# Two graph-attention layers: where layer 0's statistics, turns and normalized rows stand between two batches

### Which function is being tuned?

```python
def attention(h, adj, W, a_src, a_dst):          # per head
    f = h @ W.T                                  # features, 2048 x 256 (+ b in layer 1)
    e = leaky_relu((f @ a_src)[:, None] + (f @ a_dst)[None, :], 0.2)
    return softmax(where(adj == 0, -1e9, e), -1) @ f

h = maximum(layernorm(x), 0.0)
x = x + attention(h, adj, W0, a0_src, a0_dst)    # layer 0, one head
h = maximum(layernorm(x), 0.0)
x = x + attention(h, adj, W1, a1_src, a1_dst)    # layer 1, four heads of 64
```

### What was edited?

In the features part of an "AB" phase, VectorE takes layer 0's statistics of blocks 2 and 3 after layer 1's maxima and after the shifted scores, instead of after layer 1's third block and after the first quarter's products; layer 1's mean is taken between the first quarter's third and fourth steps. TensorE turns layer 0's first block before layer 1's last features, and its second one before the turn of the maxima; layer 1's mean follows layer 0's first features. ScalarE normalizes layer 0's second block before it copies the first turned one. In a batch's last chunk ScalarE normalizes the next features part's first two blocks before it waits for and copies layer 0's sums.

```diff
@@ -579,12 +579,13 @@
                             norm(ph, 0, 0)
                 if kind == "A":
                     norm(ph, 0, 0)
+                if kind != "B":
+                    norm(ph, 0, 1)
                 if kind == "B":
                     exps(ph, 1)
                     move_rows(kind, ph, 1)
                     return
                 move_yt(ph, 0, 0)
-                norm(ph, 0, 1)
                 if both:
                     exps(ph, 1)
                 for t in range(NC):
@@ -656,13 +657,13 @@
                         move_rows(kind, ph, 0)
                     elif e[0] == "EA":
 
+                        if c == NC - 1:
+                            norm(ph + 1, 1, 0)
+                            norm(ph + 1, 1, 1)
                         act.wait_ge(S["tile_free"], NJ * n + (RING + NJ))
                         act.wait_ge(S["x1_ready"], n + 1)
                         nc.scalar.activation(numA[:, :, :], accA[:, :, 0:F + 1], ACT.Copy)\
                             .then_inc(S["a_moved"], 1)
-                        if c == NC - 1:
-                            norm(ph + 1, 1, 0)
-                            norm(ph + 1, 1, 1)
                     elif e[0] == "T":
                         move_yt(ph + 1, 1, 0)
                     elif e[0] == "EB":
@@ -776,24 +777,27 @@
                                                     WT[L][:, kc, :], start=kc == 0, stop=kc == KC - 1)
                         last.then_inc(S["feat_done"], 1)
 
+                both = kind == "AB"
                 if kind != "A":
                     for t in range(NC):
                         if t + 1 < NC:
                             turn_y(ph, 1, t + 1)
+                        elif both:
+                            turn_y(ph, 0, 0)
                         feats(1, t)
                 if kind == "B":
                     turn_max(kind, ph, 1)
                     mean(kind, ph, 1)
                     turn_rows(kind, ph, 1)
                     return
-                both = kind == "AB"
-                turn_y(ph, 0, 0)
+                if kind == "A":
+                    turn_y(ph, 0, 0)
+                turn_y(ph, 0, 1)
                 if both:
                     turn_max(kind, ph, 1)
-                turn_y(ph, 0, 1)
+                feats(0, 0)
                 if both:
                     mean(kind, ph, 1)
-                feats(0, 0)
                 for t in range(1, NC):
                     if t + 1 < NC:
                         turn_y(ph, 0, t + 1)
@@ -1000,16 +1004,20 @@
                 else:
                     for t in range(NC):
                         move_features(t)
-                        if both and t < NC - 1:
+                        if both and t < 2:
                             statistics0(t)
                     maxima(kind, ph, 1)
+                    if both:
+                        statistics0(2)
                     shifted(kind, ph, 1)
+                    if both:
+                        statistics0(3)
                     enlarge(ph)
-                    make_parts(ph, 0)
-                    mean(kind, ph, 1)
+                    for step in range(5):
+                        part_step(ph, 0, step)
+                        if step == 2:
+                            mean(kind, ph, 1)
                     for t in range(1, NC - 1 if both else NC):
-                        if both and t == 1:
-                            statistics0(NC - 1)
                         make_parts(ph, t)
                 if kind == "A":
                     maxima(kind, ph, 0)
```

### Where does the old version spend its time?

The page is one execution under the profiler, slowest core; times in us unless marked ns, Lnnn a source line. Parts: engine busy times, 40 slices in busy tenths (PEclk is TensorE's granted clock), DMA queues, the critical chain, the costliest instruction groups (busy, mean ns, idle before and its releaser), DMA issues. The chain is left out here.

```text
span 2422.1 us, 56231 instructions
## 1 busy us (share of the span) xinstructions
PE 2222.6 (92%) x22198; PEld 1993.3 (82%) x22198; DVE 1910.4 (79%) x3342; ACT 1573.6 (65%) x3162; POOL 1000.9 (41%) x1293
## 2 busy tenths in 40 slices
PE   5998999989999899989999899998999989995776
PEld 4776899869998799978999699986999779994766
DVE  1456988779886898868887798867988689877997
ACT  3105767767776777758667676776776677673665
POOL 2111345524554155432554244451555425441555
PEclk9998999999999999999999999999999999998998
DMA  7671254323553244422444224432444224201010
GB/s 133 82 89 23 35 77 75 54 62 54 86 80 51 33 79 80 63 57 35 82 76 57 58 36 81 80 54 52 72 83 67 48 39 72 55 19 27 32 37 23
DMA packets 196583, 145.14 MB, mean 60 GB/s; under 512 B 142944, under 2 KB 144096, under 8 KB 196320
## 3 DMA queue, kind: packets, MB, share of 16 engines
q1 hardware_dynamic: 177888, 107.98, 18.7%
q0 software_dynamic: 18432, 33.56, 16.5%
HBM read 191.50 MB, written 50.66 MB: 100 GB/s over the span
## 5 line engine op out<-in xcount | busy, mean ns | idle before, releaser
L623 ACT ACTIVATE shared<-Rb,w 128x512 int8<-128x512 f32 x1728 | 1090.8, 726 | 92.0 <-DVE shared L1117 84.8
L822 PE MATMUL accA<-S,shared 128*128 128x257 f32 x4096 | 955.9, 385 | 10.7 <-ACT shared L661 3.6
L822 PEld LDWEIGHTS accA<-S,shared 128*128 128x128 f32 x4096 | 755.4, 190 | 111.1 <-DVE shared L1045 16.8
L851 PE MATMUL accB<-Sw,shared 128*128 128x130 f16 x7680 | 748.7, 220 | 27.3 <-DVE shared L1121 20.2
L857 PE MATMUL accB<-Sv,shared 128*128 128x130 f16 x7680 | 748.8, 220 | 0.0
L851 PEld LDWEIGHTS accB<-Sw,shared 128*128 128x128 fp8e4 x7680 | 525.5, 98 | 75.7 <-issue 34.2
L857 PEld LDWEIGHTS accB<-Sv,shared 128*128 128x128 fp8e4 x7680 | 514.2, 98 | 0.0
L1117 DVE TENSOR_TENSOR shared<-shared,mask 128x512 uint32<-128x512 uint32 x432 | 346.8, 803 | 189.7 <-ACT shared L623 188.1
L1045 DVE SCALAR_TENSOR_TENSOR shared<-Rb,w,mask 128x512 f32<-128x512 f32 x512 | 427.9, 845 | 86.0 <-PE accA L822 73.3
L455 POOL TENSOR_TENSOR shared<-shared 128x520 f32<-128x520 f32 x128 | 163.4, 1277 | 740.5 <-ACT shared L680 686.8
L1121 DVE TENSOR_TENSOR shared<-shared,mask 128x512 uint32<-128x512 uint32 x512 | 396.2, 774 | 10.6
(11 more groups left out here) (97 smaller groups left out, 1719.1 us busy)
## 6 DMA issues: line engine op xcount, KB each, us to landing
Rb<-R_dram SPq DMA_DIRECT2D x152, 256.0 KB, 3.3
adj_bytes<-in_adj POOLq DMA_DIRECT2D x128, 256.0 KB, 5.3
xb<-in_x SPq DMA_DIRECT2D x32, 512.0 KB, 3.9
out<-xb SPq DMA_DIRECT2D x32, 512.0 KB, 2.8
mask<-adj_bytes SPq DMA_TRANSPOSE x128, 4.5
shared<-in_W SPq DMA_DIRECT2D x2, 256.0 KB, 3.0
R_dram<-R_rows SPq DMA_DIRECT2D x8, 32.0 KB, 1.8
a_cols<-in_a SPq DMA_DIRECT2D x8, 0.2 KB, 10.7
```

The lines of the kernel that those rows point to most:

```text
L623: last = nc.scalar.activation(cmp[:, slot, jj // 2, of_pair(jj % 2, 0, CI)], Rb[:, h, :], ACT.Sign, bias=w[1][:, JG * g + jj, h:h + 1], sc ...
L822: last = nc.tensor.matmul(accA[:, k, 0:F + 1], tiles[:, j % RING, k * P:(k + 1) * P], S0[:, j, 0:F + 1], start=j == 0, stop=j == NJ - 1)
L851: nc.tensor.matmul(acc[:, bank, col:col + NP], bits[:, g % BRING, 1, jj // 2, of_pair(jj % 2, k * P, P)], Sw[:, j, h, :, :].rearrange("p a ...
```

### How fast was the old version?

| | before |
|---|---|
| median of three runs | 2422.02 us |
| profiled execution, its own time | 2423.86 us |
| its span in the profile | 2422.1 us |
| TensorE (matmul) busy | 2222.6 us (92%) |
| VectorE busy | 1910.4 us (79%) |
| ScalarE busy | 1573.6 us (65%) |
| GpSimd busy | 1000.9 us (41%) |
| mean granted TensorE clock | 0.977 |

### Faster or slower?

Change in run time: -1.2%.

The changed kernel takes 2391.49 us (median of 4 runs, 2386.99 to 2395.9) against 2420.69 us (4 runs, the three above and one more, 2418.65 to 2422.64): a ratio of 0.9876, 95% interval 0.9862 to 0.989, so about 29 us less. The profiled execution was the shortest of the four, 2386.99 us at a mean granted clock of 0.983; two of the others ran at 0.978 and took 2395.5 and 2395.9 us. Its span against the span before differs by 36.9 us, and of that only about 29 us belong to the median.

What follows compares the result with a forecast made beforehand. A chain of small waits between two batches, seven times, with no engine full, was taken as the bound; 3.35 + 2, about 5 us each, gives 35 us, cut to 33 us: 2389 us, range 2375 to 2408 us.

Steps and rivals of the forecast that it cites:

- the sum for the hole: Between two batches: 3.35 + 2, about 5 us each, seven times 35 us, less a little for attention's waits: 33 us.
- the closed hole: Between two batches: issuing layer 0's last statistics about 7 us earlier removes waits of ScalarE (4.82 us) and TensorE (4.91 us).
- VectorE becomes the limit: At the first masked tile: ScalarE comes some 7 us earlier, VectorE's products only about 2 us, so VectorE limits.
- The strongest way to the other side: Two statistics delay layer 1's exponentials and products about 2 us net in each of seven stretches: 2436 us; slower, chance 0.07.
- Normalized rows ahead of the copy of sums: At batch boundaries: ScalarE's eight normalizations, 4.03 us, fit its 7.01 us wait for sums; first blocks turned 1 to 2 us earlier.
- The first layer-0 turn fills a gap in layer 1's features.: On TensorE between two batches: transposing layer 0's first block fits idle time in layer 1's features; no size given.
- the other moves: Between two batches: the changes besides issuing layer 0's last statistics earlier, called smaller; only ScalarE's normalizations got a size, 1 to 2 us.
- the attention's own waits: In the attention after each stretch: they swallow a little of the 35 us gain, leaving 33 us.

### Why was the prediction right, and what in it was not?

The forecast was 2389 us (2375 to 2408); measured were 2391.49 us. The kernel became 29 us faster because layer 0's last statistics no longer hold up ScalarE and TensorE between two batches: moving VectorE's small steps alone brought 40 us, and a new order on TensorE took about 18 us of that back. The main cause was forecast rightly. That the total came so close is partly luck: the sum for the hole was some 7 us too small, a cost of about 18 us was put at nothing, and the two, with the normalized rows' gain of 5 to 9 us, nearly cancel.

**The main cause: the closed hole, shown.** The forecast took layer 0's last statistics, which ran behind the first quarter's products, for the cause of a 4.82 us wait of ScalarE and a 4.91 us wait of TensorE in each stretch between two batches. With VectorE's part of the change alone, which moves these statistics (and the ones before them, and layer 1's mean), the kernel went from 2422.7 to 2382.45 us, more than the whole change gains; with everything but that part it took 2402.17 us and VectorE still waited 3.15 us behind its products for ScalarE's compares. The forecast's estimate that the statistics come 7 us earlier was a little small: from the start of the stretch they came after 34.5 us (759.42 to 793.93) and now after 25.9 us (466.16 to 492.10).

**VectorE becomes the limit: right.** The forecast's sum for one stretch was 3.35 us, the wait of the first masked tile (the start of the next attention) behind VectorE's products, plus 2 us by which these would end earlier. In the second of the seven stretches the products ended 48.2 us after the start of the stretch before and 46.3 us after it now, 1.9 us earlier, and the masked tile follows with no idle time. Six extra instructions, 2.05 us together, in that place cost 20.8 us in the changed kernel and nothing (ratio 1.0006) in the kernel before. The shortest stretch went from 57.35 us (clock 0.97) to 51.97 us (clock 1.00), 5.4 us against the 5 us of the forecast. The strongest way to the other side, that the two statistics ahead of the products cost more than the early start gives, did not happen, and for another reason than the forecast gave: only one of the two is new there, and both now run where VectorE had been waiting (0.68 and 1.41 us). With VectorE's part alone, and no earlier start, the products began 28.5 us after the start of the stretch, against 28.3 us in the kernel before.

**Normalized rows ahead of the copy of sums: right.** The forecast said that they would go into ScalarE's wait for the sums and bring 1 to 2 us for each boundary. The wait fell from 7.01 to 3.10 us. Added to VectorE's part alone they shortened a stretch at full clock from 52.25 to 50.94 us, 1.3 us, and brought the kernel from 2382.45 to 2373.62 us, 8.8 us (5.3 us when each is set against the kernel before that ran beside it).

**The step that failed: "The first layer-0 turn fills a gap in layer 1's features."** (A turn is TensorE's transposition of a normalized block.) The gap in the kernel before was 0.90 us of TensorE waiting for VectorE to move a feature block:

```profile
495.82 2.05 PE L775 MATMUL accA<-WT,shared 128*128 128x264 f32 x8 [0.90 <-DVE shared L993]
```

It was made by the third block's statistics, which stood ahead of that move on VectorE, and the change itself takes these away. Without the gap the turn is 1.04 us ahead of layer 1's maxima: at full clock a stretch is 51.97 us with the new order on TensorE and 50.94 us without it. Moreover that order puts layer 1's mean behind layer 0's first features, for which TensorE has to wait 3.15 us in one piece. Where the clock falls there, to 0.50 in the third stretch, the mean takes 1.97 us instead of 1.05 us, and VectorE waits up to 2.17 us for it, 7.5 us over the run. With the rest of the change, but the turns and the mean in their old order, the kernel took 2373.62 us, so the new order costs about 18 us of the gain; without the normalized rows ahead it cost 19 us (2382.45 against 2401.77 us). Set against the kernel before beside each, the two are 16 and 23 us. The forecast counted it among "the other moves" with no price at all.

**What the sum for the hole left out.** The closed hole was worth 40 us and not the forecast's 33 us. The forecast's 3.35 us was a fair value: over the seven stretches the wait added up to 23.9 us, 3.4 us each, from 2.8 us where the granted clock was 0.97 to 3.9 us where it was 0.91, so what the lower clock cost before was already in the row that the forecast read (clock 0.94). But the sum stopped at the first masked tile. Behind it VectorE had waited another 1.51 us for ScalarE in each stretch; with VectorE's part alone the work from there to the end takes about 0.7 us less, some 5 us in all. Besides, 3.35 + 2 was rounded down to 5 us, and 2 us were taken off for the attention's own waits, which was not needed: the attention of a batch took 227.6 us before and after.

That the falls of the clock, and not something else, make the changed kernel's runs differ by 9 us is only argued, from the mean clocks of 0.983 and 0.978 that go with the shorter and the longer runs. Behind the same 3.15 us wait of TensorE the granted clock was 0.50 in the third stretch and 1.00 in the second. The Trainium skill, page "TensorE: Matmul & The Clock Gate", Part 1, says that the array drops to 1.2 GHz when it idles and that the gate's phase is not tied to the kernel's start, so that the same kernel can meet it differently; these two stretches agree.

### What carries over to other kernels?

When a small statistic feeds a chain over three engines, issue it ahead of the bulk work of its engine, even where that bulk work is what ends the stretch: here the statistics of a block take under 2 us, and their late start held up two engines for 4.8 us each time. Look for a place where that engine waits anyway: there one block's statistics delayed VectorE's products by only 0.1 us. Before an instruction is moved into an idle gap, look at what makes the gap: if the same change removes it, the move only delays, here by 1.03 us in each stretch. And run the parts of a change alone: here one part of three cost about 18 us while the whole looked like a clear gain.

### What did the runs show of the hardware that was not expected?

GpSimd's small steps lengthen beside VectorE's products, and that made the hole longer than the work in it. The kernel before, timeline of GpSimd between 511 and 516 us, with VectorE in its products:

```profile
511.08 1.02 POOL L416 TENSOR_SCALAR var_eps<-mv 128x4 f32<-128x4 f32 x1 [13.50 <-DVE mv L896]
512.16 1.65 POOL L417 TENSOR_SCALAR neg_mean<-mv 128x4 f32<-128x4 f32 x1
513.89 1.38 POOL L420 TENSOR_TENSOR rstd<-var_eps,minus_half 128x4 f32<-128x4 f32 x1
```

The changed kernel, the third block's statistics, ahead of the products:

```profile
491.02 0.23 POOL L416 TENSOR_SCALAR var_eps<-mv 128x4 f32<-128x4 f32 x1 [7.11 <-DVE mv L900]
491.31 0.23 POOL L417 TENSOR_SCALAR neg_mean<-mv 128x4 f32<-128x4 f32 x1
491.62 1.11 POOL L420 TENSOR_TENSOR rstd<-var_eps,minus_half 128x4 f32<-128x4 f32 x1
```

The same three steps take 4.2 us from first start to last end beside the products, and 1.7 us clear of them. The change does not take the fourth block's steps out of that company: beside the first quarter's products they take 3.8 us (494.20 to 498.00 us), but they start early enough that nobody waits for them. The Trainium skill, page "GPSIMD Engine Reference", section 8 (Key points), says that GpSimd shares its SBUF interfaces with VectorE and contends, among others, with instructions of two SBUF inputs; these rows agree, as far as they go: the products are such instructions with one-input steps between them, and no run took the two apart.

What a fall of TensorE's clock costs is set by what stands behind it. Behind the 3.15 us wait the clock was 1.00 in the changed kernel's second stretch and 0.50 in its third; in the third VectorE waited 2.17 us for the mean, in the second not at all. With the mean ahead of that place, in the kernel that took 2373.62 us, VectorE had no wait for it. But that order is no protection: in one stretch of that kernel (clock 0.94) layer 0's last twenty feature matmuls took 7.61 us instead of 4.71 us behind another wait, VectorE waited 3.18 us for them, and the stretch was 2.5 us longer.
